# Attention on eight cores: the product with the values in four 32-column strips of the PE array

### Which function is being tuned?

```python
q, k, v = (to_heads(q), to_heads(k), to_heads(v))          # b, 8, 256, 8
attn = jnp.einsum('bhnd,bhmd->bhnm', q, k) * scale
...                                                        # entropy of the softmax gives keep, one count per head
kth = jnp.take_along_axis(srt, idx, axis=-1)
sparse = jnp.where(attn >= kth, attn, -jnp.inf)
p = jax.nn.softmax(sparse, axis=-1)
out = jnp.einsum('bhnm,bhmd->bhnd', p, v)
out = out.transpose(0, 2, 1, 3).reshape(b, n, c)
out = out @ proj_w.T + proj_b
...
x = x + attention(group_norm(x))
```

### What does the change do?

The 128x64 stationary operand becomes 128x32. Each head's two matmuls of 256 moving columns become four of 128: key half c and query half n go to the 32-column strip QT*n + c of the array, that is to PSUM partitions 32*(QT*n + c) onward, with the four heads of a group g side by side in 32 channels and the groups side by side in the free dimension. `values` shrinks from 72 to 40 columns per head. The PSUM tile is now 128 partitions by 256 instead of 64 by 256. The key halves are summed only by the projection, whose weights ACT lays out once per strip (`proj_rows`, eight small copies before the first copy of `keptT`). `share` is built for each strip, in eight matmuls in place of two; the projection takes four matmuls in place of one, the query halves from partitions 0 to 63 and 64 to 127 into two banks.

```diff
--- before.py
+++ after.py
@@ -144,8 +144,9 @@
         k_half = sb("k_half", [P, 2, L])
         v_sb = sb("v_sb", [64, L])
 
-        STEP = 64 + HD
+        STEP = 32 + HD
         values = sb("values", [P, QT, HEADS * STEP])
+        proj_rows = sb("proj_rows", [P, 2, 64])
         attn, prob = (sb(k, [P, TILES, L]) for k in ("attn", "prob"))
         weighted = sb("weighted", [P, TILES // 2, L])
         work, kept = state_all, read_all
@@ -157,7 +158,7 @@
         neg_top = sb("neg_top", [P, 4, TILES])
         Z, lnZ, mlz, floor, rZ, ent_row, Z2, rZ2 = (
             sb(k, [P, TILES]) for k in ("Z", "lnZ", "mlz", "floor", "rZ", "ent_row", "Z2", "rZ2"))
-        row_share, share = sb("row_share", [P, QT, 64]), sb("share", [64, L])
+        row_share, share = sb("row_share", [P, QT, 64]), sb("share", [P, 2, P])
         ent_sum_sb = sb("ent_sum_sb", [P, HEADS])
         gate_hid = sb("gate_hid", [16, HEADS])
         gsum, gexp, gden, keep = (sb(k, [P, TILES]) for k in ("gsum", "gexp", "gden", "keep"))
@@ -171,7 +172,7 @@
         rank8 = sb("rank8", [P, 8])
         short8, within8, pick8, hit8 = (sb(k, [P, TILES, 8]) for k in ("short8", "within8", "pick8", "hit8"))
         more_thr = sb("more_thr", [P, TILES])
-        oT = sb("oT", [64, L])
+        oT = sb("oT", [P, 2, P])
 
 
         se_prod = sb("se_prod", [64, L])
@@ -211,7 +212,7 @@
         AT = sems("at", ("pad", "shifted", "side", "qk_ps", "k", "q", "v_ps", "v", "vT_ps", "values", "scores_ps", "scores",
                          "best", "neg", "above", "pushed", "exps", "logZ", "mlz", "floor", "clipped", "zeros", "ent_zero", "ent_rows", "weighted",
                          "ent_ps", "ent_sum", "ent_all", "gate_hid", "gate_ps", "gate_lin", "gate_exp", "tie",
-                         "masked", "turned", "keptT", "pv", "row_share", "share_ps", "share", "oT", "proj_ps"))
+                         "masked", "turned", "keptT", "pv", "row_share", "share_ps", "share", "oT", "proj_rows", "proj_ps"))
         x2_ready, l2_out, x3_ready = sem("x2_ready"), sem("l2_out"), sem("x3_ready")
         SE = sems("se", ("raw", "off", "dot", "se1_ps", "h", "se2_ps", "w", "scale", "mul", "add"))
         out_ready = sem("out_ready")
@@ -227,7 +228,7 @@
         SCORE_BANK = {h: k for k, h in enumerate(ORDER)}
 
         WARM_BANK = SCORE_BANK[ORDER[0]]
-        TURN_BANK, PV_BANK, PROJ_BANK, SHARE_BANK = (0, 1, 2), 3, 6, 7
+        TURN_BANK, PV_BANK, PROJ_BANK, SHARE_BANK = (0, 1, 2), 3, (4, 5), 6
         peeled, replaced = ORDER[:PEELED], ORDER[PEELED:]
 
         def tiles_of(h):
@@ -580,10 +581,35 @@
 
             h = ORDER[k]
             pe.wait_ge(AT["keptT"], k + 1)
-            for c in range(QT):
-                ins = pe.matmul(bank(PV_BANK, 64), values[:, c, 64 * h:64 * h + 64], keptT[k % TURNS][:, c, :],
-                                start=(k == 0 and c == 0), stop=(k == HEADS - 1 and c == QT - 1))
+            g, r = divmod(h, HEADS // 2)
+            for n in range(QT):
+                for c in range(QT):
+                    strip = 32 * (QT * n + c)
+                    ins = pe.matmul(psum[strip:strip + 32, PV_BANK, P * g:P * g + P],
+                                    values[:, c, STEP * h - HD * r:STEP * h - HD * r + 32], keptT[k % TURNS][:, c, P * n:P * n + P],
+                                    start=(k == 0), stop=(k == HEADS - 1), skip_group_check=True)
             ins.then_inc(AT["pv"], 1)
+
+        def shares_pe(pe):
+
+            pe.wait_ge(AT["row_share"], 1)
+            for g in range(2):
+                for n in range(QT):
+                    for c in range(QT):
+                        strip = 32 * (QT * n + c)
+                        ins = pe.matmul(psum[strip:strip + 32, SHARE_BANK, P * g:P * g + P], row_share[:, n, 32 * g:32 * g + 32], W["ident"],
+                                        start=(g == 0), stop=(g == 1), skip_group_check=True)
+            ins.then_inc(AT["share_ps"], 1)
+
+        def project_out_pe(pe):
+
+            pe.wait_ge(AT["proj_rows"], 2 * QT * QT)
+            pe.wait_ge(AT["oT"], 1)
+            for n in range(QT):
+                for g in range(2):
+                    ins = pe.matmul(bank(PROJ_BANK[n], 64, P), proj_rows[64 * n:64 * n + 64, g, :], oT[64 * n:64 * n + 64, g, :],
+                                    start=(g == 0), stop=(g == 1))
+            ins.then_inc(AT["proj_ps"], 1)
 
         @block.tensor
         def _(pe):
@@ -643,13 +669,9 @@
                 turn_pe(pe, k)
                 if k > 0:
                     values_pe(pe, k - 1)
-            pe.wait_ge(AT["row_share"], 1)
-            for t in range(QT):
-                ins = pe.matmul(psum[0:64, SHARE_BANK, P * t:P * t + P], row_share[:, t, :], W["ident"], start=True, stop=True)
-            ins.then_inc(AT["share_ps"], 1)
+            shares_pe(pe)
             values_pe(pe, HEADS - 1)
-            pe.wait_ge(AT["oT"], 1)
-            pe.matmul(bank(PROJ_BANK, 64), W["proj"], oT[:], start=True, stop=True).then_inc(AT["proj_ps"], 1)
+            project_out_pe(pe)
 
 
             keep_warm(pe, WARM_BANK, 4)
@@ -823,6 +845,9 @@
             act.wait_ge(AT["gate_lin"], 1)
             act.activation(gexp[:], gsum[:], ACT.Exp, scale=-1.0).then_inc(AT["gate_exp"], 1)
             act.preload_act_table_set(SILU)
+            for strip in range(QT * QT):
+                for g in range(2):
+                    act.copy(proj_rows[32 * strip:32 * strip + 32, g, :], W["proj"][32 * g:32 * g + 32]).then_inc(AT["proj_rows"], 1)
             for k in range(HEADS):
                 act.wait_ge(AT["turned"], k + 1)
                 if k >= TURNS:
@@ -830,7 +855,7 @@
                 act.copy(keptT[k % TURNS], bank(TURN_BANK[k % TURNS], P, 512).rearrange("p (c n) -> p c n", c=QT)).then_inc(AT["keptT"], 1)
 
             act.wait_ge(AT["share_ps"], 1)
-            act.copy(share[:], bank(SHARE_BANK, 64)).then_inc(AT["share"], 1)
+            act.copy(share[:], bank(SHARE_BANK).rearrange("p (g n) -> p g n", g=2)).then_inc(AT["share"], 1)
 
 
             mamba_in_act(act, 2)
@@ -1165,9 +1190,10 @@
                             rZ2[:].rearrange("p (h t) -> p t h", t=QT).unsqueeze(3).to_broadcast([P, QT, HEADS, HD])).then_inc(AT["row_share"], 1)
             dve.wait_ge(AT["pv"], HEADS)
             dve.wait_ge(AT["share"], 1)
-            dve.tensor_tensor(oT[:], bank(PV_BANK, 64), share[:], ALU.mult).then_inc(AT["oT"], 1)
+            dve.tensor_tensor(oT[:], bank(PV_BANK).rearrange("p (g n) -> p g n", g=2), share[:], ALU.mult).then_inc(AT["oT"], 1)
             dve.wait_ge(AT["proj_ps"], 1)
-            dve.scalar_tensor_tensor(x2[:], bank(PROJ_BANK, 64), W["proj_b"], x1[:], ALU.add, ALU.add).then_inc(x2_ready, 1)
+            dve.scalar_tensor_tensor(x2[:].rearrange("p (n c) -> p n c", n=QT), psum[0:64, PROJ_BANK[0]:PROJ_BANK[1] + 1, 0:P],
+                                     W["proj_b"], x1[:].rearrange("p (n c) -> p n c", n=QT), ALU.add, ALU.add).then_inc(x2_ready, 1)
 
 
             dve.wait_ge(x2_ready, 1)
```

### Where does the old version spend its time?

How to read it: one execution, slowest core, us unless ns; L and a number is a source line. 1 busy time by engine, 2 the same in 40 slices (tenths; PEclk the granted TensorE clock), 3 DMA queues, 4 the chain that set the end, 5 groups by cost and what they waited for, 6 DMA issues and landing times.

```text
span 160.7 us, 1616 instructions; the slowest of 8 cores (156.7 to 160.7 us)
## 1 busy us (share of the span) xinstructions
PE 116.2 (72%) x455; PEld 66.9 (42%) x455; DVE 107.9 (67%) x292; ACT 76.1 (47%) x174; POOL 45.2 (28%) x66
## 2 busy tenths in 40 slices
PE   6519995259666987975999598949989751785820
PEld 1207564048442346841323196325553440564410
DVE  1412069999964724899966999769614398999451
ACT  3015475960007812899999941323330599800000
POOL 1130405999999640000028000000001025400010
PEclk9955559957999699999555555699999999598796
DMA  3997000000000000000000000000000000000000
GB/s 88 238 299 161 7 0 0 0 4 0 4 0 0 0 2 0 0 0 0 4 0 0 0 2 0 0 2 0 6 0 0 0 0 0 0 0 0 0 0 16
DMA packets 761, 3.35 MB, mean 21 GB/s; under 512 B 112, under 2 KB 176, under 8 KB 624
## 3 DMA queue, kind: packets, MB, share of 16 engines
q1 hardware_dynamic: 752, 3.25, 8.0%
HBM read 3.19 MB, written 0.07 MB: 20 GB/s over the span
## 4 chain that ended last, share of the span: by engine, by line
PE 36%; DVE 25%; issue 17%; ACT 10%; DMA 5%; POOL 2%; DVEq 1%; SPq 1%; POOLq 0%; ACTq 0%
DVE state_all L921 7%; DMA table_mid<-in_mid 5%; PE psum L584 5%; PE psum L529 4%; PE psum L539 3%; ACT decay L712 3%; DVE read_all L1000 3%; DVE top L965 3%; PE psum L520 3%; PE psum L575 3%; PE psum L515 2%; PE psum L405 2%; POOL state_all L291 2%; ACT above L755 2%; PE psum L436 1%
## 5 line engine op out<-in xcount | busy, mean ns | idle before, releaser
L436 PE MATMUL psum<-read_all,table_mid 128*128 128x256 f32 x64 | 19.9, 458 | 12.9 <-DVE read_all L928 12.8
L921 DVE TENSOR_TENSOR_SCAN state_all<-decay,state_all 128x1024 f32<-128x1024 f32 x8 | 21.2, 2655 | 0.6 <-ACT decay L712 0.4
L436 PEld LDWEIGHTS psum<-read_all,table_mid 128*128 128x128 f32 x64 | 13.7, 229 | 17.3 <-DVE read_all L928 15.4
L269 POOL TENSOR_TENSOR gn_rs<-gn_var,neg_half 64x1 f32<-64x1 f32 x4 | 2.2, 552 | 60.2 <-DVE gn_var L861 60.2
L755 ACT ACTIVATE above<-attn,neg_top 128x256 bf16<-128x256 f32 x42 | 18.4, 501 | 0.0
L965 DVE MAX8 top<-psum 128x8 f32<-128x256 f32 x42 | 15.2, 418 | 3.0 <-PE psum L539 3.0
L539 PE MATMUL psum<-above,push 128*128 128x256 bf16 x42 | 13.1, 359 | 4.9 <-ACT above L755 4.0
L388 PE MATMUL psum<-zeros 128*128 128x512 bf16 x49 | 15.2, 457 | 1.2 <-DVE zeros L1094 1.2
L291 POOL TENSOR_TENSOR state_all<-dtu,b_copy 128x1024 f32<-128x1024 f32 x4 | 11.5, 2874 | 10.1 <-DVE dtu L904 7.4
L712 ACT ACTIVATE decay<-dt,negA 128x255 f32<-128x255 f32 x32 | 13.2, 494 | 1.7 <-DVE dt L902 1.7
L708 ACT ACTIVATE negA<-negA 128x16 f32<-128x16 f32 x2 | 0.4, 216 | 22.4 <-DVE negA L884 22.4
(11 more groups left out here) (232 smaller groups left out, 229.8 us busy)
## 6 DMA issues: line engine op xcount, KB each, us to landing
table_late<-in_late SPq DMA_DIRECT2D x1, 1216.0 KB, 13.6
table_mid<-in_mid SPq DMA_DIRECT2D x1, 749.5 KB, 8.8
table_early<-in_early SPq DMA_DIRECT2D x1, 457.0 KB, 5.6
rows<-in_rows SPq DMA_DIRECT2D x1, 352.0 KB, 14.2
rows<-in_rows SPq DMA_DIRECT2D x1, 208.0 KB, 13.9
table_first<-in_first SPq DMA_DIRECT2D x1, 128.5 KB, 2.7
out<-out_sb SPq DMA_DIRECT2D x1, 64.0 KB, 2.0
```

Source lines behind the costliest of these rows:

```text
L436: ins = pe.matmul(bank(MAMBA_BANK["y"]), W["ident"], read[g][:, j, :], start=False, stop=(g == NCH - 1 and j == PER - 1))
L921: dve.tensor_tensor_scan(flat, decay[g][:].rearrange("p j t -> p (j t)"), flat, 0.0, ALU.mult, ALU.add).then_inc(m["scanned"], 1)
```

### How fast was the old version?

| what | us |
|---|---|
| median of 3 runs (lowest, highest) | 160.6 (160.36, 161.14) |
| the profiled execution's own time | 162.44 |
| its span, slowest core (core 7) | 160.7 |
| spans of all cores | 156.7 to 160.7 |
| busy in the span: PE, DVE, ACT, POOL | 116.2, 107.9, 76.1, 45.2 |
| PE on the values product, 32 records | 8.6 |
| PE on the transposes, 32 records | 5.2 |

### What happened to the run time?

The kernel now needs 0.9% less time.

The kernel after takes 159.53 us (median of 7 runs, 159.33 to 160.33), the kernel before beside it 161.16 us (7 runs): ratio 0.991, 95% interval 0.9888 to 0.9932, so about 1.45 us less. Ratios compare runs in the faster of the program's two states alone, so a ratio need not be the quotient of two medians. The profiled execution took 159.72 us, with a span of 157.9 us on its slowest core.

What follows compares the result with a forecast made beforehand. PE was taken to bound the kernel where the change acts, until DVE's masks bind. The terms -1.4 + 0.55 - 0.35 + 0.1 gave -1.1 us; the forecast was 159.2 us, range 157.2 to 161.9.

Steps and rivals of the forecast that it cites:

- PE sets the pace: Where the change acts, PE was to be the bound: a head costs 0.59 us of transposes and 1.01 us of values product.
- the strips overlap only in part: Values product: about 0.55 us a head in place of 0.88; shares: 16 records in about 1.0 us in place of 0.44.
- the first heads will wait for masks: Attention heads: the first ones wait for DVE's masks, so the saving counts for four heads, 1.4 us.
- the last values product gives 0.35 us back: End of the attention: the last values product was to be 0.35 us shorter, against 0.55 us more for the shares.
- the projection costs 0.1 us more: Projection: it grows from 2 to 8 records of half the length, +0.1 us.
- the weight copies of ACT lie in idle time: ACT: its eight weight copies come before its first copy of the turned blocks, in idle time.
- The strongest way named to the other side: Strips do not overlap: values gain nothing, shares cost 1.76 us, projection 0.4 us more, time 162.3 us; slower overall got 0.22.
- up to 3 us if all four strips ran together: Attention: with all four strips running together, up to 3 us off, the last mask (114.64 us) then being the bound.

### Why was the prediction right, and where its steps were not?

The sum promised 1.1 us of saving. From the 160.6 us of the kernel before that is 159.5 us; the forecast was 159.2 us, and the prediction names no term for the other 0.3 us. The kernel took 159.53 us, 1.45 us less than the kernel before beside it (161.16 us, ratio 0.991, interval 0.9888 to 0.9932). The direction and the size held, but two steps of the sum missed by more than the forecast saving, in opposite directions: that the sum came near is in part luck.

The change acts between two instructions of DVE, the first mask of the attention and the one that writes `x2`. From the start of the one to the start of the other it took 15.53 us before and 14.09 us after. This is "the stretch" in what follows.

**The main cause.** The four 32-column strips run together. A head's product of eight records takes 0.36 us of PE time where it took 1.01 us. With the last six heads' products all sent to a single strip, the same eight records took 0.99 us and the kernel was as slow as before (ratio 0.9995, interval 0.9971 to 1.002), so the narrower weights alone are worth nothing. By themselves the strips shorten the stretch by 2.90 us; 1.46 us of that is lost again, because PE, now faster, waits for masks and its clock falls behind the wait.

**"PE sets the pace."** Right for the kernel before. With DVE's search for the thresholds of the last four heads moved ahead of the first mask, so that all masks come without a break, the old layout still needed 15.48 us for the stretch, against 15.53 us.

**The step that the strips overlap only in part, 0.55 us a head and 1.0 us for the shares.** It failed. It assumed that the two records of a strip follow each other and the next strip can start only with the second. The product measured 0.36 us, and the shares 0.48 us for 16 records, 0.04 us more than the old four. In the trace four of a product's eight records are under way within 0.05 us and the other four start 0.13 us later; in a single strip they start 0.11 us apart. A record does not name its strip, but this is what four strips look like that start at once, each with its second record behind its first.

The Trainium skill, "TensorE: Matmul & The Clock Gate", section "Measured speedup vs the span model", has 2.38 times for three 32-column strips. Here four strips gave 0.99 / 0.36 = 2.75 times, change-over from the transposes included; no run here has three.

**The step that the first heads will wait for masks, so that only four heads count.** Right. The fifth head's transposes start 6.55 us after the first mask, before 6.59 us. All that the first heads save turns into a pause of PE of 1.84 us. With all masks early the strips saved 4.80 us of the stretch (15.48 - 10.68) and not 1.44.

**What the sum did not have: the clock.** PE idles for those 1.84 us, and its granted clock then falls: on the slowest core from 1.00 to 0.50, its lower level of 1.2 GHz, for some 3 us (0.55 on average over 3.7 us). On every one of the eight cores the mean clock of the 2.5 us from the fifth head on was between 0.50 and 0.73, and in the kernel before it was 1.00 on all of them. Eight filler matmuls in the pause kept the clock at 1.00 and brought the stretch from 14.09 to 12.63 us. So the fall of the clock costs 1.46 us, as much as the change gains.

**The step that the last values product gives 0.35 us back.** It missed in its path. It and the shares were to cost 0.2 us more together (+0.55 - 0.35). At full clock the time from the shares' start to `oT` fell by 0.36 us, from 1.33 to 0.97 us, but `oT` now waits for ACT's copy of the shares (0.38 us) and no longer for the last product.

**The step that the projection costs 0.1 us more.** Right: from `oT` to `x2` 1.27 us against 1.16 us. **The step that the weight copies of ACT lie in idle time.** Right: they end 2.1 us before its next work.

The sum, over the stretch, with full overlap taken from the run with the filled pause:

| term | predicted us | measured us | from |
|---|---|---|---|
| start of the fifth head | 0 | -0.04 | 6.55 - 6.59 |
| fifth head to `oT`, at full clock: product, shares and last product | -1.2 | -2.98 | 4.80 (filled pause) - 7.78 |
| clock behind the pause | 0 | +1.47 | 6.27 - 4.80 |
| `oT` to `x2` | +0.1 | +0.11 | 1.27 - 1.16 |
| sum | -1.1 | -1.44 | 14.09 - 15.53 |

The strongest way named to the other side, strips that do not overlap at all and 162.3 us, did not come: the strips do overlap. The run with one strip does not price that branch, as its shares kept their four strips; it took 161.58 us beside 161.7 us of the kernel before.

The forecast named up to 3 us if all four strips ran together, with the last mask as the bound. With the clock held up the stretch is 2.90 us shorter (15.53 - 12.63), so the size was good, but the bound was another: the fifth head's masks hold PE up, and behind them PE sets the pace (the last head's transposes start 9.44 us after the first mask, in that run the last mask ends at 8.91 us). The change did not reach those 2.90 us, because nothing in the sum asked what PE's shorter work does to its clock.

### What carries over to other kernels?

When a product fills only a few of the array's columns, spread independent pieces of it over 32-column strips: four pieces here took 0.36 us in place of 0.99 us. Then look at once for the pause that the faster engine leaves, and read the granted clock behind it: here a pause of 1.84 us cost as much as the whole change won, and eight matmuls on zeros in it gave that back. The pause alone does not tell: one of 1.20 us in the same place, and one of 2.08 us in the kernel before, left the clock at 1.00. To price such a change, measure a stretch between two instructions near it rather than the whole time: here it agreed to 0.02 us on most cores, where single executions of one kernel were 1 us apart.

### What did the runs show of the hardware that was not expected?

- Sixteen fp32 records of 128 moving columns over 32 weight columns took 0.48 us in four strips, 30 ns each, where a record of 128 columns in the old shares was 110 ns.
- The change between the full 128-column transposes and the products costs no more with strips than without. An estimate from the rows: before, a head took 0.59 + 1.01 = 1.60 us, where its records alone are 4 x 0.11 + 4 x 0.22 = 1.32 us; after, 0.59 + 0.36 = 0.95 us, where they are 4 x 0.11 + 8 x 0.03 = 0.68 us. That leaves 0.28 and 0.27 us.
- A pause of PE of 1.84 us, after 3.69 us in which it was busy for 3.53 us at clock 1.00, was followed by a fall of the granted clock to 0.50, on all eight cores. The transposes behind it took up to 1.05 us in place of 0.59 us. With the products in one strip, the pause in the same place was 1.19 to 1.20 us, and the clock stayed at 1.00 on all eight.
- A longer pause was not always followed by a fall. Core 7 of the kernel before idled for 2.08 us in front of its first transposes, after warming matmuls, and went on at 1.00. With the late masks made early, core 1 of the kernel after idled there for 1.95 us, PE having been busy for 2.13 of 4.10 us at clock 1.00, and went on at 0.61. What decides between them is not shown.
